# A layer in four stages: where the last stage's loads, the router's load and ten casting loads are issued

## The edit

The last eight of stage f's 24 loads are issued by SyncE in stage f itself (`left=8`). The first 14 casting loads are issued in stage m, one per three tiles in place of one per two, and ten more by GpSimd at the head of stage g. ScalarE issues the router's load at `ENDED[7] + 12`, which is code tile 170 of 320, where before this stood at the end of the stage. For that the output scales (`SNO`) have another place in memory, over `XH`; they are loaded once the last query tile is done, and their split into parts is at other code tiles.

```diff
--- before.py
+++ after.py
@@ -85,6 +85,8 @@
 PART_CODES = CODE_TILES // CODE_LOADS * NT
 CODE_SLOTS = G_TILES // CODE_TILES
 TABLES = 5 * 16
+F_LEFT = 8
+CODES_IN_M = 14
 
 
 def gqa_tables(arena):
@@ -233,12 +235,12 @@
             for sem, count in self.freed[q - RING]:
                 eng.wait_ge(sem, count)
 
-    def load(self, eng, name):
+    def load(self, eng, name, left=0):
 
         names = list(self.streams)
         at = names.index(name) + 1
         end = self.first_group[names[at]] if at < len(names) else len(self.freed)
-        until = min(end + RING, len(self.freed))
+        until = min(end + RING, len(self.freed)) - left
         for q in range(self.issued, until):
             if self.is_codes[q]:
                 continue
@@ -1001,14 +1003,12 @@
             codes = 0
             for n in range(4, M_TILES):
                 st.low(pool, "m", n)
-                if 2 * codes + 5 <= n - 6:
+                if codes < CODES_IN_M and 3 * codes + 5 <= n - 6:
                     st.load_codes(pool, codes)
                     codes += 1
                 if JOIN_AT <= n < JOIN_AT + C * JOIN_EVERY and (n - JOIN_AT) % JOIN_EVERY == 0:
                     cols = slice((n - JOIN_AT) // JOIN_EVERY * FEAT, ((n - JOIN_AT) // JOIN_EVERY + 1) * FEAT)
                     pool.tensor_tensor(R[:, cols], R[:, cols], H[:, cols], ALU.add).then_inc(joined, 1)
-            for j in range(codes, RING):
-                st.load_codes(pool, j)
             pool.wait_ge(joined, C)
             write.pool(pool)
 
@@ -1190,14 +1190,14 @@
         ROWS_EARLY = EARLY_BYTES // (4 * P)
         SN = [ar.shared("SN0", env["early"], EARLY_BYTES), ar.sb("SN1", [P, N_QKV * 2 - ROWS_EARLY, P])]
         SNR = [ar.over(f"SN{n}", f"SNR{n}", [P, SN[n].shape[1], P], F32R) for n in range(2)]
-        SNO = ar.over("SN0", "SNO", [P, O_CHAINS, NT])
-        SNOR = ar.over("SN0", "SNOR", [P, O_CHAINS, NT], F32R)
         high_rows = ar.sb("high_rows", [P, 8, P], F32R)
         xn = env["H"]
         norm = Norm(s, ar, R, xn, env["row_stats"])
         low = Arena(nc, "g_low_", env["parts_at"], env["after_parts"])
         XH = low.sb("XH", [P, KD, P], F16)
         XL = low.sb("XL", [P, KD, P], F16)
+        SNO = low.over("XH", "SNO", [P, O_CHAINS, NT])
+        SNOR = low.over("XH", "SNOR", [P, O_CHAINS, NT], F32R)
         ST, STO, rt, mask, sel = env["tables"]
         INV = low.sb("INV", [P, N_QKV, KD, 4])
         INVO = low.sb("INVO", [P, 4 * O_CHAINS, NH])
@@ -1371,7 +1371,7 @@
         SPLIT_ROWS = (9, 44, 56)
         AT_SCORES = (118, 148, 166, 184, 202, 222, 242, 262)
         SCORES, MAX, EXP, INVERT, NORMALISE, TURN, COPY, VALUES, HIGH, LOW = 0, 1, 4, 8, 10, 18, 20, 23, 25, 28
-        LOAD_O_ROWS = ENDED[7] + 12
+        LOAD_O_ROWS, ROUTER = ENDED[N_QKV - 1] + 3, ENDED[7] + 12
 
         def step(i, k):
 
@@ -1379,9 +1379,8 @@
 
         SUM = [step(i + 1, 14) for i in range(NKV - 1)] + [step(NKV - 1, 32)]
         SUM_ADD = [at + 3 for at in SUM]
-        SPLIT_O = [step(i, 14) for i in range(3, NKV)] + [step(NKV - 1, 20)]
+        SPLIT_O = [step(NKV - 1, at) for at in (-8, -4, 0, 14, 18, 22)]
         SUMS_SCALED, ZERO_O = SUM_ADD[-1] + 2, SUM_ADD[-1] + 8
-        ROUTER = ZERO_O + 10
 
         bc = lambda ap: ap.unsqueeze(1).broadcast_to([ap.shape[0], REP, P])
         flat = lambda ap: ap.rearrange("p a n -> p (a n)")
@@ -1390,7 +1389,7 @@
         def _(sp):
             sp.dma_start(SN[0][:, :, :], t["g_scale_rows"][:, 0:ROWS_EARLY, :]).then_inc(rows_loaded, 16)
             sp.dma_start(SN[1][:, :, :], t["g_scale_rows"][:, ROWS_EARLY:, :]).then_inc(rows_loaded, 16)
-            st.load(sp, "g")
+            st.load(sp, "g", F_LEFT)
 
         @block.gpsimd
         def _(pool):
@@ -1462,6 +1461,8 @@
             ratios(0, slice(0, FIRST_SETS))
             pool.tensor_copy(ident16[:, :], ident[:, :]).then_inc(mask_set, 1)
             pool.tensor_copy(mask16[:, :], mask[:, :]).then_inc(mask_set, 1)
+            for j in range(CODES_IN_M, RING):
+                st.load_codes(pool, j)
             items = [(CODE_TILES * (j - RING + 1), lambda j=j: st.load_codes(pool, j)) for j in range(RING, CODE_SLOTS)]
             items += [(SPLIT_ROWS[n], lambda n=n: split_rows(n)) for n in range(3)]
             items += [(SPLIT_O[m], lambda m=m: split_step(3 + m // 3, m % 3)) for m in range(6)]
@@ -1638,11 +1639,11 @@
                 act.activation(XS_high[:, :], score_bank[:, 0:P], ACT.Copy).then_inc(xs_high, 1)
 
             def load_o_rows():
+                act.wait_ge(st.codes_used, last_tile(N_QKV - 1) + 1)
+                act.dma_start(SNO[:, :, :], t["g_scale_rows_o"]).then_inc(o_rows_loaded, 16)
+
+            def load_router():
                 act.wait_ge(zero_done, ropes_until(2 * ROWS_EARLY // 4 - 1))
-                act.dma_start(SNO[:, :, :], t["g_scale_rows_o"]).then_inc(o_rows_loaded, 16)
-
-            def load_router():
-                act.wait_ge(zero_o_done, O_CHAINS)
                 act.dma_start(env["early"][:, :, 0:AR], t["f_router"]).then_inc(env["router_loaded"], 16)
 
             def copy_raw(c):
```

More of the change, by code:

```diff
@@ L1640, in load_o_rows @@
             def load_o_rows():
-                act.wait_ge(zero_done, ropes_until(2 * ROWS_EARLY // 4 - 1))
+                act.wait_ge(st.codes_used, last_tile(N_QKV - 1) + 1)
                 act.dma_start(SNO[:, :, :], t["g_scale_rows_o"]).then_inc(o_rows_loaded, 16)
             def load_router():
-                act.wait_ge(zero_o_done, O_CHAINS)
+                act.wait_ge(zero_done, ropes_until(2 * ROWS_EARLY // 4 - 1))
                 act.dma_start(env["early"][:, :, 0:AR], t["f_router"]).then_inc(env["router_loaded"], 16)
```

## The computation

```python
def reference(x, pos_BxS, ctx_1024, ...):
    x = x + _L0_xattn_ref(_layernorm(x, axis=-1), ...)   # read, 16-head attention, write; read, gated unit on ctx, write
    x = x + _L0_attn_ref(_layernorm(x, axis=-1), ...)    # quantised grouped-query attention
    x = x + _L0_ffn_ref(_layernorm(x, axis=-1), ...)
    return x

# in _L0_attn_ref: 32 query heads on 8 key/value heads, 4-bit codes stored as int32, a scale for each 128 rows
def _dequant_matmul(x, qw, scales):
    w = (qw.astype(jnp.float32) - ZERO) * jnp.repeat(scales, GS, axis=0)
    return x @ w
...
# _L0_ffn_ref
base_out = jnp.einsum('bsi,oi->bso', x, base_w) + base_b
res_hidden = jnp.einsum('bsi,ri->bsr', x, A)
logits = jnp.einsum('bsi,ei->bse', x, router_w)
probs = jax.nn.softmax(logits, axis=-1)
topw, topi = jax.lax.top_k(probs, TOP_K)
topw = topw / (jnp.sum(topw, axis=-1, keepdims=True) + 1e-06)
combine = jnp.sum(jax.nn.one_hot(topi, num_experts, dtype=x.dtype) * topw[..., None], axis=-2)
delta = jnp.einsum('bse,bsr,eor->bso', combine, res_hidden, B)
return base_out + delta * SCALING
```

## The kernel as it stood

| what | value |
|---|---|
| time, median of 3 runs | 467.38 us (466.22 to 467.69) |
| the profiled execution's own time | 466.48 us |
| its span on the slowest core (core 0) | 464.7 us |
| spans of the eight cores | 456.7 to 464.7 us |
| TensorE, VectorE, ScalarE, GpSimd busy | 81%, 72%, 57%, 42% |
| share of 16 DMA engines: GpSimd's queue (20.97 MB, casting) | 53.6% |
| share of 16 DMA engines: SyncE's queue (37.08 MB) | 24.3% |
| casting loads: issue to landing, median | 88.3 us |
| chain of waits: share of `early<-in_f_router` | 7% |

### One profiled run, no edit

One profiled execution on the slowest core, in us unless ns is written; L12 is line 12 of the kernel. 1 busy time (PEld: TensorE's weight loads), 2 busy tenths in 40 slices (PEclk: granted clock), 3 DMA queues, 4 the chain that ended last, 5 costly groups with the idle time before them and its releaser, 6 DMA issues.

```text
span 464.7 us, 9758 instructions; the slowest of 8 cores (456.7 to 464.7 us)
## 1 busy us (share of the span) xinstructions
PE 375.9 (81%) x3832; PEld 327.3 (70%) x3832; DVE 335.0 (72%) x509; ACT 265.7 (57%) x793; POOL 193.9 (42%) x199
## 2 busy tenths in 40 slices
PE   3939798568779947998989989989988994349996
PEld 2918787566558747897979888879978883337565
DVE  2787717576986689989889777667787775353895
ACT  1526633445467403866786887877877771253471
POOL 0453002176767422296395555546533100400552
PEclk9867889788888989999999999999999998576999
DMA  7999960223999999999999999999999879990001
GB/s 194 329 340 307 347 239 1 76 92 23 77 84 85 85 87 156 117 87 87 86 89 86 87 89 92 144 83 85 89 87 87 78 242 305 337 305 0 2 0 45
DMA packets 20577, 60.80 MB, mean 131 GB/s; under 512 B 5538, under 2 KB 6050, under 8 KB 20020
## 3 DMA queue, kind: packets, MB, share of 16 engines
q0 software_dynamic: 5760, 20.97, 53.6%
q1 hardware_dynamic: 11394, 37.08, 24.3%
q10 hardware_dynamic: 3378, 2.14, 1.9%
HBM read 122.57 MB, written 0.52 MB: 265 GB/s over the span
## 4 chain that ended last, share of the span: by engine, by line
PE 31%; DVE 14%; ACT 8%; DMA 7%; issue 2%; POOL 2%; DVEq 0%; ACTq 0%; POOLq 0%
PE g_bank L1725 10%; PE g_bank L1726 9%; DMA early<-in_f_router 7%; DVE g_bank L1502 5%; ACT g_bank L1633 4%; ACT g_E L1667 2%; PE g_bank L1780 2%; DVE WL L299 1%; PE f_bank L319 1%; PE g_bank L1798 1%; DVE g_low_INV L1484 1%; PE f_bank L321 1%; PE f_bank L320 1%; PE g_bank L1744 1%; PE g_bank L1791 1%
## 5 line engine op out<-in xcount | busy, mean ns | idle before, releaser
L1633 ACT ACTIVATE g_bank<-g_bank,tables_ST 128x128 f32<-128x128 f32 x292 | 80.4, 361 | 31.5 <-PE g_bank L1726 31.0
L299 POOL TENSOR_TENSOR WL<-ring,WH 128x512 fp32r<-128x512 f32 x49 | 66.7, 1373 | 75.7 <-ACT WH L290 75.5
L1725 PE MATMUL g_bank<-g_low_XH,ring 128*128 128x128 f16 x768 | 91.9, 219 | 7.1 <-DVE g_bank L1502 2.8
L1726 PE MATMUL g_bank<-g_low_XL,ring 128*128 128x128 f16 x768 | 91.7, 219 | 0.0
L1502 DVE TENSOR_TENSOR g_bank<-g_bank,tables_ST 128x512 f32<-128x512 f32 x117 | 76.4, 692 | 18.3 <-PE g_bank L1726 17.4
L290 ACT ACTIVATE WH<-ring 128x512 fp32r<-128x512 f32 x105 | 62.6, 627 | 42.0 <-PEq L173 14.8
L1725 PEld LDWEIGHTS g_bank<-g_low_XH,ring 128*128 128x128 fp8e4 x768 | 74.4, 98 | 11.8 <-DVE g_bank L1502 4.8
L299 DVE TENSOR_TENSOR WL<-ring,WH 128x512 fp32r<-128x512 f32 x56 | 59.7, 1098 | 23.9 <-ACT WH L290 23.7
L1726 PEld LDWEIGHTS g_bank<-g_low_XL,ring 128*128 128x128 fp8e4 x768 | 75.1, 98 | 1.1 <-issue 1.0
L1725 PE MATMUL g_bank<-g_CH,ring 128*128 128x128 f16 x512 | 62.9, 219 | 6.1 <-ACT g_bank L1633 4.6
L1502 DVE TENSOR_TENSOR g_bank<-g_bank,tables_STO 128x512 f32<-128x512 f32 x79 | 52.9, 694 | 19.4 <-PE g_bank L1726 18.9
(11 more groups left out here) (348 smaller groups left out, 790.7 us busy)
## 6 DMA issues: line engine op xcount, KB each, us to landing
ring<-in_g_stream POOLq DMA_DIRECT2D x40, 512.0 KB, 88.3
ring<-in_m_stream SPq DMA_DIRECT2D x26, 512.0 KB, 19.3
ring<-in_f_stream SPq DMA_DIRECT2D x24, 512.0 KB, 18.5
ring<-in_a_stream SPq DMA_DIRECT2D x8, 512.0 KB, 15.8
residual<-in_x SPq DMA_DIRECT2D x4, 256.0 KB, 6.9
early<-in_a_read SPq DMA_DIRECT2D x1, 1024.0 KB, 10.7
early<-in_m_read SPq DMA_DIRECT2D x1, 1024.0 KB, 4.9
early<-in_g_scale_rows SPq DMA_DIRECT2D x1, 1024.0 KB, 14.3
```

Of the source, the lines that this page charges most:

```text
L299: eng.tensor_tensor(self.WL[n % PART_SLOTS][:, :], self.tile(name, t), f32(self.WH[n % PART_SLOTS][:, :]), ALU.subtract).then_inc(self.lo_ ...
L1633: last = act.activation(dst[:, j, :], src[:, j, :], ACT.Copy, scale=ratio(c, k)[:, j:j + 1])
L1725: pe.matmul(bank[:, cols], codes[:, cols], high[:, k, :], start=k == 0 and j == 0, stop=False, skip_group_check=True)
L1726: mm = pe.matmul(bank[:, cols], codes[:, cols], low_part[:, k, :], start=False, stop=True, skip_group_check=True)
```

## On the chip

New time over old: 1.0154, so slower.

| | before | after |
|---|---|---|
| time, median | 467.01 us (466.22 to 467.69, 4 runs) | 474.37 us (472.9 to 475.1, 4 runs) |
| ratio, 95% interval | | 1.0154 (1.0122 to 1.0186) |
| span of the slowest core | 464.7 us (core 0) | 471.1 us (core 1) |

The kernel became 1.5% slower. The page of the kernel after, its slices of 11.8 us: TensorE has a hole in the 32nd and 33rd slice (0 and 4 tenths, 365 to 389 us).

What follows compares the result with a forecast made beforehand. Data movement and the hand-over between two stages were taken to set the end. Gains of 8.6 (hand-over), 6.2 (router wait) and 4 (clock), less 0.5 (early router), made 18.3 us: 449 us, between 444 and 455.

Steps and rivals of the forecast that it cites:

- The hand-over: Start of the last stage: with sixteen loads instead of 24, SyncE frees it at 392.3 instead of 400.91 us, gaining 8.6 us.
- The pace assumed for it: SyncE's issue of the last stage's loads: one per 1.15 us from about 372.1, so sixteen are done by 390.5 us.
- The router's wait and the clock: Last stage: router loaded at code tile 170 removes TensorE's idle time, minus 6.2 us; more time at full clock, minus 4.
- The sum of the two gains: Earlier last-stage start, 8.6 us, added to the router's wait, 6.2 us, and the clock, 4 us.
- the cost of the early router: Casting-load period: 0.66 MB more may delay the casting loads' end by 2 us, mostly hidden by SyncE's slack: plus 0.5.
- The stated way to a slower kernel: Casting stream runs dry around the stage boundary or is slowed over 20 us: about 471 us; slower given chance 0.03.

## Review

### Why the prediction was wrong

The forecast was 449 us, 18 us faster; measured were 474.37, 7.4 us slower (ratio 1.0154, 1.0122 to 1.0186).

**Main cause.** The router matrix, now loaded at code tile 170, is written to memory in 2,048 pieces of 320 B. Beside the casting loads each DMA engine took one such piece for each casting packet of about 0.7 us (339 beside 339 from 345 to 360 us), so the router took 90.0 us to land. The output scales stood behind it in ScalarE's queue and landed 50.1 us after their issue (15.5 before). GpSimd, which works in order, waited 29.6 us for them with the last head group's normalisation behind; TensorE was idle for 18.8 us. The issue of the scales also held ScalarE for 6.4 us in place of 0.36. The quantised stage's compute grew from 218.8 to 243.9 us on the slowest core. With the router's place in memory packed (144 packets, same bytes, same queue, same time) it landed in 13.9 us, the scales in 14.2, and the kernel took 0.9623 (0.9575 to 0.9671) of the time before. Measured on another chip and applied to 467.01 us, that is an estimate of 449.4 us, about what was forecast for the change itself. With the router's load moved alone to SyncE's queue, unpacked and at the same time, it was 0.9625 (0.9572 to 0.9679): the router still took 80.0 us, but the scales landed in 16.1.

The Trainium skill, "DMA: Bandwidth & Descriptors", section on queues, rings and completion order, says that each DMA engine takes turns between the queues it has work for, a packet at a time. The trace agrees: from 345 to 360 us 339 records of ScalarE's queue beside 339 of GpSimd's. The same section of the Trainium skill gives about nine to seventeen descriptors as typical of a packet. Here the measurement differs and decides: a turn was worth one piece of 320 B, as 128 turns of a casting packet's 0.69 us make 88 us, and 90.0 were measured.

**The hand-over: right.** The forecast was that SyncE, with sixteen loads instead of 24 to issue, no longer holds the stage, for 8.6 us. The hand-over went from 9.8 to 1.0 us. The pace assumed for it, 1.15 us for each load, was wrong, with no harm: sixteen loads took 11.8 us, not 18.4. In the kernel before, the issue of one load took 0.3 to 0.9 us among the first seven and 1.6 to 2.2 us from 387.8 us on, so the mean of 24 was too long for the first sixteen.

**The router's wait and the clock: right in kind, somewhat large.** 6.2 us of waiting and 4 us of clock were forecast; the last stage went from 63.8 to 55.2 us, 8.6 in place of 10.2. How the 8.6 divide between the wait and the clock was not measured.

**The sum of the two gains missed that they hang together.** With the last stage's last eight loads issued late, and nothing else changed, the kernel before went from 473.56 to 472.76 us: the last stage began at once, and on one of the two slowest cores ScalarE then waited 11.7 us for the router, which landed 30.5 us after its issue. In the changed kernel both gains came, because both parts were there, so this did not cause the miss.

**The step that failed: the cost of the early router.** The forecast priced it by its bytes, 0.66 MB in the period of the casting loads, as 2 us more for them and 0.5 us in the sum. That part held: SyncE could begin the last stage's loads 202.7 us into the quantised stage in place of 199.8 on the slowest cores (199.9 to 202.7 against 197.9 to 201.2 over all eight). What was not priced, and so stood at nothing in the sum, is the router's own landing and what stands behind it in its queue. In its place the runs showed 90.0 us for the router, 50.1 us for the scales and a cost of 25.1 us in the quantised stage. Much of this was at hand: 2,048 pieces of 320 B are in the shape of the copy, the kernel before showed them taking 32.6 us beside SyncE's loads, and the diff put the scales' load behind them. In the kernel after, GpSimd wanted the scales 20.6 us after their issue (326.2 to 346.8).

**The order on GpSimd turned a late load into a stall.** The forecast did not look at the new places of the scales' split. With the splits put behind the last normalisation in the changed kernel, both loads just as late (89.2 and 49.4 us), it took 0.9858 (0.9771 to 0.9944) of the time before, some 3% below the changed kernel; TensorE was then idle for 7.35 us at the first product with the scales, not for 18.8 us. Between this kernel and the one with the router packed (0.9623) lies what the late scales cost without that order.

**The stated way to a slower kernel was not the one that came.** A dry spell of the casting stream around the stage boundary was named, or a casting stream slowed by over 20 us. There was neither: the DMA share was 1.00 or above in every stretch from 171 to 231 us, the last stage's loads, which wait for the last codes, began 2.9 us later in the stage on the slowest core, and the ten postponed casting loads cost nothing that the traces show. They were not run by themselves.

**Left open.** Of the 25.1 us more compute, 18.8 are TensorE's idle time before the last head group's transposes. Two things fall into the other 6.3: TensorE's 3.7 us of waiting behind ScalarE's issue of the scales, and a granted clock of 0.73 to 0.80 from 330 to 345 us and 0.50, its lower level (1.2 of 2.4 GHz), from 375 to 385 us, each behind a time in which TensorE was idle. Their shares were not measured apart. Open too is what the postponed casting loads are worth: with the router back at its late place and the rest of the change kept, the kernel took 0.9888 (0.9839 to 0.9938) of the time before, and with the eight late loads alone 0.998 by the medians.

### What to carry to other kernels

Price a load by its pieces as well as by its bytes: count the runs that are contiguous on both sides, take the share of one DMA engine (here 128 of 2,048), multiply by the turn that the trace shows for the traffic beside it, and look at what follows in the same queue. Pack a load of many small pieces, or give it a queue where nothing urgent stands behind it; issued early in its unpacked form, it moved the harm here. When a diff moves a wait on an engine that works in order, read what stands behind the wait, and when two fixes guard the same stage, ask what each is worth while the other is missing.

### What the runs showed of the hardware

A small piece cost a turn, and a turn cost what the neighbour's packet cost. Over all cores and runs the same 2,048 pieces took 75.5 to 92.1 us beside casting loads. Beside SyncE's loads, whose packets hold 3.6 KB (10.07 MB in 2,765), they took 29.6 to 33.3 us, and 14.7 to 23.8 us on five cores of two runs. Three of those five, in the kernel with only the eight late loads, took 15.7 to 16.4 us: there a pause between two bursts of SyncE's loads let 1,050 to 1,139 pieces through in 2 us, beside 57 to 171 packets. By the 1,139 of them, 71 to an engine, a piece without a neighbour took about 0.03 us, an estimate. The packed form of 144 packets took 13.9 to 14.7 us beside casting loads and 9.6 to 11.5 us beside SyncE's.

The delay did not reach the scales from another queue: with the router on SyncE's queue the scales on ScalarE's took 16.1 us, the router itself 80.0. Issuing a load into a queue that held the unpacked router also held the issuing engine: ScalarE took 6.1 to 7.7 us to issue the scales in the kernel after, on all eight cores, 0.36 us in the kernel before, and 0.33 us behind a packed router, which had landed by then. An issue is not free on an engine that also computes.
